# Exponents of a recurrence on ScalarE, keys first, and weight rounding placed later, in an eight-core transformer kernel

## The edit

- The products come in the order k0, k1, v0, v1, r0, r1, and each waits for its own mixed weights. The sum of the absolute weights comes after them.
- Instead of four exponents, VectorE forms two differences, d1 = (w + o) - k and d2 = (u + k) - o. ScalarE makes exp(-relu(d)) and exp(-relu(-d)) of each, with two Relu and two Exp activations.
- The sums wait for the first pair of exponentials, and for the second pair where they need it. The first half's output follows the second half's sums.
- The ternary rounding and its scales come after the recurrence: w1 between the two normalizations, w2 after them. The small products with the second normalization's bias come after the first half of the hidden layer.
- The first modulation weights and the identity are loaded by ScalarE's queue, not SyncE's.
- Of the identity products before the second half's output product, 14 are left of 27.

```diff
-        KVR = [("k", 0), ("r", 0), ("r", 1), ("k", 1), ("v", 0), ("v", 1)]
+        def wkv_difference(which):
+            return arr(2 + which)[:, SEQ:2 * SEQ]
+        KVR = [("k", 0), ("k", 1), ("v", 0), ("v", 1), ("r", 0), ("r", 1)]
...
@@ sync
-            sp.dma_start(wmod[:, 0], wmod_in[0]).then_inc(s("ld_first"), 16)
-            sp.dma_start(ident[:], ident_in).then_inc(s("ld_first"), 16)
...
@@ tensor
-            pe.wait_ge(s("abs_sum"), 2)
-            pe.matmul(ps[:, 6, 0:2], ones[:], small[:, 0:2], start=True, stop=True).then_inc(s("abs_mm"), 1)
-            pe.wait_ge(s("mixed"), 6)
             pe.wait_ge(s("mod_ready"), 1)
-            pe.wait_ge(s("abs_read"), 1)
             for which, c in KVR:
+                bank, j = ps[:, KVR_BANK[which, c], :], "kvr".index(which)
+                pe.wait_ge(s("mixed"), 2 * j + 2)
                 pe.wait_ge(s("hT"), NCH * LN["a0"] + c + 1)
...
+            pe.wait_ge(s("abs_sum"), 2)
+            pe.wait_ge(s("kvr_read"), kvr_done["k", 1])
+            pe.matmul(ps[:, 5, 0:2], ones[:], small[:, 0:2], start=True, stop=True).then_inc(s("abs_mm"), 1)
...
                 if c:
-                    idle(pe, 7, 27)
+                    idle(pe, 7, 14)
                 pe.wait_ge(s("wkv"), c + 1)
...
-            pe.wait_ge(s("ternary"), 2)
+            pe.wait_ge(s("ternary"), 1)
             pe.wait_ge(s("hT"), NCH * (LN["in0"] + 1))
-            for j in range(4):
-                last = pe.matmul(ps[:, 3, 0:1], w(0, "w2")[:, j * C:(j + 1) * C], col("ln2_b", j),
-                                 start=(j == 0), stop=(j == 3))
-            last.then_inc(s("b2_mm"), 1)
-            pe.wait_ge(s("w2_scaled"), 1)
...
             hidden(0)
+            pe.wait_ge(s("ternary"), 2)
+            for j in range(4):
+                last = pe.matmul(ps[:, 3, 0:1], w(0, "w2")[:, j * C:(j + 1) * C], col("ln2_b", j),
+                                 start=(j == 0), stop=(j == 3))
+            last.then_inc(s("b2_mm"), 1)
+            pe.wait_ge(s("w2_scaled"), 1)
             outputs("b0", out_b0, amid=True)
...
@@ scalar
+            act.dma_start(wmod[:, 0], wmod_in[0]).then_inc(s("ld_first"), 16)
+            act.dma_start(ident[:], ident_in).then_inc(s("ld_first"), 16)
             act.wait_ge(s("ld_cols"), 16)
...
-            def wkv_exponentials(c):
-                for i, k in enumerate((0, 1, 3, 2)):
-                    act.wait_ge(s("wkv_in"), 4 * c + i + 1)
-                    x = wkv_temp(k)[:, tok(c)]
-                    act.activation(x, x, ACT.Exp).then_inc(s("wkv_exp"), 1)
-            for n in range(4):
-                kvr_copy(n)
-            wkv_exponentials(0)
+            def wkv_weights(c, which):
+                of = 4 * c + 2 * which
+                x = wkv_difference(which)[:, tok(c)]
+                plus, minus = (wkv_temp(2 * which + k)[:, tok(c)] for k in ((1, 0), (0, 1))[which])
+                act.wait_ge(s("wkv_in"), 2 * c + which + 1)
+                act.activation(plus, x, ACT.Relu).then_inc(s("wkv_relu"), 1)
+                act.activation(minus, x, ACT.Relu, scale=-1.0).then_inc(s("wkv_relu"), 1)
+                act.wait_ge(s("wkv_relu"), of + 1)
+                act.activation(plus, plus, ACT.Exp, scale=-1.0).then_inc(s("wkv_exp"), 1)
+                act.wait_ge(s("wkv_relu"), of + 2)
+                act.activation(minus, minus, ACT.Exp, scale=-1.0).then_inc(s("wkv_exp"), 1)
+            kvr_copy(0)
+            kvr_copy(1)
+            wkv_weights(0, 0)
+            kvr_copy(2)
+            wkv_weights(0, 1)
+            kvr_copy(3)
+            wkv_weights(1, 0)
+            wkv_weights(1, 1)
             for n in range(4, 6):
                 kvr_copy(n)
-            wkv_exponentials(1)
...
@@ vector
-                dve.scalar_tensor_tensor(out=x0, in0=before, scalar=wdecay, in1=after, op0=ALU.add,
+                dve.scalar_tensor_tensor(out=wkv_difference(0)[:, part], in0=before, scalar=wdecay, in1=k[:, part], op0=ALU.add,
                                          op1=ALU.subtract).then_inc(s("wkv_in"), 1)
-                dve.tensor_tensor(x1, k[:, part], after, ALU.subtract).then_inc(s("wkv_in"), 1)
-                link(dve.scalar_tensor_tensor(out=x2, in0=k[:, part], scalar=u, in1=before, op0=ALU.add, op1=ALU.max))
-                dve.scalar_tensor_tensor(out=x3, in0=k[:, part], scalar=u, in1=x2, op0=ALU.add, op1=ALU.subtract
-                                         ).then_inc(s("wkv_in"), 1)
-                dve.wait_ge(s("wkv_in"), 4 * c + 3)
-                dve.tensor_tensor(x2, before, x2, ALU.subtract).then_inc(s("wkv_in"), 1)
+                dve.scalar_tensor_tensor(out=wkv_difference(1)[:, part], in0=k[:, part], scalar=u, in1=before, op0=ALU.add,
+                                         op1=ALU.subtract).then_inc(s("wkv_in"), 1)
...
             for c in range(NCH):
                 wkv_exponents(c)
-            for c in range(NCH):
-                wkv_sums(c)
+            wkv_sums(0)
+            wkv_quotient(0)
+            wkv_sums(1)
+            wkv_output(0)
+            wkv_quotient(1)
+            wkv_output(1)
             modulations(1, slice(1, 4), 6)
+            ternary_scales()
+            layernorm("b0", "a0")
+            ternary(0, "w1")
+            layernorm_turned("in0", 0)
+            ternary(1, "w2")
...
@@ gpsimd
                 pool.wait_ge(s("wkv_num"), c + 1)
+                pool.wait_ge(s("kvr_read"), kvr_done["r", c])
                 x = wkv_temp(0)[:, tok(c)]
```

More of the change, by code:

```diff
@@ L778, in _ @@
             layernorm("a0")
-            pe.wait_ge(s("abs_sum"), 2)
-            pe.matmul(ps[:, 6, 0:2], ones[:], small[:, 0:2], start=True, stop=True).then_inc(s("abs_mm"), 1)
-            pe.wait_ge(s("mixed"), 6)
             pe.wait_ge(s("mod_ready"), 1)
-            pe.wait_ge(s("abs_read"), 1)
             for which, c in KVR:
+                bank, j = ps[:, KVR_BANK[which, c], :], "kvr".index(which)
+                pe.wait_ge(s("mixed"), 2 * j + 2)
                 pe.wait_ge(s("hT"), NCH * LN["a0"] + c + 1)
-                bank, j = ps[:, KVR_BANK[which, c], :], "kvr".index(which)
                 pe.matmul(bank, arr(0)[:, (2 * j) * C:(2 * j + 1) * C], h_chunk(c), start=True, stop=False)
@@ L789, in _ @@
                           stop=True).then_inc(s("kvr_mm"), 1)
+            pe.wait_ge(s("abs_sum"), 2)
+            pe.wait_ge(s("kvr_read"), kvr_done["k", 1])
+            pe.matmul(ps[:, 5, 0:2], ones[:], small[:, 0:2], start=True, stop=True).then_inc(s("abs_mm"), 1)
             pe.wait_ge(s("ld_w13"), 64)
-            pe.wait_ge(s("kvr_read"), kvr_done["r", 1])
+            pe.wait_ge(s("kvr_read"), kvr_done["v", 0])
             modulations(range(1, 4), 6)
@@ L1436, in _, with ternary_scales, ternary @@
             dve.tensor_scalar(small[:, 17:18], small[:, 16:17], -1.0, None, ALU.mult)
[L1437 to L1444, removed]
+            def ternary_scales():
+                dve.wait_ge(s("abs_mm"), 1)
+                link(dve.tensor_scalar(small[:, 2:4], ps[:, 5, 0:2], 1.0 / (H1 * C), 1e-5, ALU.mult, ALU.max))
+                link(dve.reciprocal(small[:, 4:6], small[:, 2:4]))
+                link(dve.reciprocal(small[:, 6:8], small[:, 4:6]))
+            def ternary(k, name):
                 x = w(0, name)
@@ L1462, in wkv_exponents @@
                 before, after = o_[:, part], o_[:, 1 + c * CH:1 + (c + 1) * CH]
-                x0, x1, x2, x3 = (x[:, part] for x in (t0, t1, t2, t3))
                 dve.wait_ge(s("kvr_read"), kvr_done["k", c])
@@ L1479, in wkv_sums @@
                 x0, x1, x2, x3, x4, y_ = (x[:, part] for x in (t0, t1, t2, t3, wkv_tv, y))
-                dve.wait_ge(s("wkv_exp"), 4 * (c + 1))
+                dve.wait_ge(s("wkv_exp"), 4 * c + 2)
                 dve.wait_ge(s("kvr_read"), kvr_done["v", c])
@@ L1484, in wkv_sums @@
                 link(dve.tensor_tensor_scan(q_[:, past], x0, x1, q_[:, c * CH:c * CH + 1] if c else 0.0, ALU.mult, ALU.add))
+                dve.wait_ge(s("wkv_exp"), 4 * c + 4)
                 link(dve.tensor_tensor(x0, x2, p_[:, part], ALU.mult))
@@ L1489, in wkv_sums, with wkv_quotient, wkv_output @@
                 link(dve.tensor_tensor(x2, x2, x3, ALU.add))
-                link(dve.reciprocal(x1, x2))
+            def wkv_quotient(c):
+                link(dve.reciprocal(t1[:, tok(c)], t2[:, tok(c)]))
+            def wkv_output(c):
+                part = tok(c)
                 dve.wait_ge(s("wkv_tr"), c + 1)
-                dve.tensor_tensor(y_, x0, x1, ALU.mult).then_inc(s("wkv"), 1)
+                dve.tensor_tensor(y[:, part], t0[:, part], t1[:, part], ALU.mult).then_inc(s("wkv"), 1)
             for c in range(NCH):
                 wkv_exponents(c)
-            for c in range(NCH):
-                wkv_sums(c)
-            modulations(1, slice(1, 4), 6)
+            wkv_sums(0)
[4 more added lines that the diff above has]
+            wkv_output(1)
+            modulations(1, slice(1, 4), 6)
```

(5 more changed lines are left out.)

## The program it belongs to

```python
k = einsum(x * mix_k + xx * (1 - mix_k), W_key)      # xx: x of the token before
v = einsum(x * mix_v + xx * (1 - mix_v), W_value)
r = einsum(x * mix_r + xx * (1 - mix_r), W_receptance)
w = -exp(time_decay)

def step(carry, kv_t):                               # over the tokens
    p, q, o = carry
    kt, vt = kv_t
    no = maximum(o, u + kt)
    A, Bc = exp(o - no), exp(u + kt - no)
    y = (A * p + Bc * vt) / (A * q + Bc)
    no2 = maximum(w + o, kt)
    A2, B2 = exp(w + o - no2), exp(kt - no2)
    return ((A2 * p + B2 * vt, A2 * q + B2, no2), y)
attention = einsum(sigmoid(r) * wkv, W_output)

def ternary_quant(w):                                # for w1 and w2
    scale = 1.0 / clip(mean(abs(w)), 1e-5)
    return clip(round(w * scale), -1.0, 1.0) / scale

h = layer_norm(x, ln1_g, ln1_b)
h = gelu(h @ ternary_quant(w1).T + b1)
out = layer_norm(h, ln2_g, ln2_b) @ ternary_quant(w2).T + b2
```

## The kernel as it stood

| what | before |
|---|---|
| time, median of 3 runs (lowest to highest) | 612.4 us (602.42 to 632.29) |
| the profiled execution's own time | 604.4 us |
| its span on the slowest core, 7 | 602.6 us |
| spans of the 8 cores | 590.2 to 602.6 us |
| busy share of the span: TensorE, VectorE, ScalarE, GpSimd | 85%, 64%, 40%, 10% |
| busy from 29.40 to 43.50 us: TensorE, VectorE, ScalarE, GpSimd | 4.10, 13.82, 4.00, 4.58 us |
| busy from 43.50 to 54.50 us: TensorE, VectorE, ScalarE, GpSimd | 9.40, 10.79, 0.69, 1.65 us |
| granted TensorE clock in 0 to 29.4, 29.4 to 43.5, 43.5 to 54.5 us | 1.00, 0.68, 0.78 |
| granted TensorE clock of cores 0 to 3, cores 4 to 7 (medians) | 0.920, 0.895 |

### Profiler output for the unedited kernel

The page is one execution under the profiler, slowest core; times in us unless marked ns, Lnnn a source line. Parts: engine busy times, 40 slices in busy tenths (PEclk is TensorE's granted clock), DMA queues, the critical chain, the costliest instruction groups (busy, mean ns, idle before and its releaser), DMA issues.

```text
span 602.6 us, 9481 instructions; the slowest of 8 cores (590.2 to 602.6 us)
## 1 busy us (share of the span) xinstructions
PE 510.9 (85%) x3780; PEld 264.7 (44%) x3780; DVE 388.7 (64%) x785; ACT 242.1 (40%) x362; POOL 58.0 (10%) x100
## 2 busy tenths in 40 slices
PE   3838678899977889999998889999977578999986
PEld 2427455577355444343334554444436222333334
DVE  5899574753564777777731265546579498999703
ACT  3420342330031344665776332222222305878872
POOL 1031201110000100000000000000005000010100
PEclk9968899877876578889988789999998776999998
DMA  7500002806129800000000609000003837000000
GB/s 213 145 1 0 2 0 70 298 2 118 27 82 182 153 6 2 2 2 4 1 2 3 211 16 240 4 0 0 1 18 105 225 70 125 3 3 1 2 2 10
DMA packets 23922, 35.42 MB, mean 59 GB/s; under 512 B 2862, under 2 KB 16886, under 8 KB 23598
## 3 DMA queue, kind: packets, MB, share of 16 engines
q1 hardware_dynamic: 23878, 34.82, 23.3%
HBM read 27.39 MB, written 7.27 MB: 58 GB/s over the span
## 4 chain that ended last, share of the span: by engine, by line
PE 53%; DVE 21%; issue 8%; ACT 7%; DMA 6%; SPq 2%; POOL 2%; POOLq 0%; ACTq 0%; DVEq 0%
PE ps L693 10%; PE ps L675 5%; PE ps L940 5%; PE ps L949 5%; PE ps L650 5%; PE ps L951 5%; DVE mcol L1283 4%; ACT work L1105 4%; PE ps L899 3%; DMA ks<-kd 3%; DMA kd<-work 2%; PE ps L705 2%; DVE stats L1344 2%; PE ps L886 2%; DVE xn L1355 2%
## 5 line engine op out<-in xcount | busy, mean ns | idle before, releaser
L1283 DVE TENSOR_REDUCE mcol<-ps 128x2 f32<-128x1024 f32 (+3 forms) x160 | 165.0, 1062 | 45.7 <-PE ps L634 25.1
L1105 ACT ACTIVATE work<-ps 128x1024 f32<-128x1024 f32 (+3 forms) x160 | 141.7, 898 | 78.9 <-PE ps L634 42.4
L693 PE MATMUL ps<-work 128*32 128x256 f32 (+2 forms) x1216 | 96.5, 395 | 4.6 <-ACT xn L1087 4.1
L650 PE MATMUL ps<-ks,qs 48*128 48x512 bf16 (+4 forms) x320 | 63.2, 398 | 11.7 <-DVE mcol L1283 4.4
L675 PE MATMUL ps<-qs,ks 51*128 51x256 bf16 (+2 forms) x448 | 61.9, 321 | 3.9 <-DMA qs<-mpart 1.7
L592 PE MATMUL ps<-ident 128*128 128x128 f32 x400 | 54.8, 302 | 0.5 <-ACT work L1076 0.5
L592 PEld LDWEIGHTS ps<-ident 128*128 128x128 f32 x400 | 53.5, 218 | 2.8 <-issue 2.7
L1757 POOL TENSOR_TENSOR rstd<-var,mhalf 128x4 f32<-128x4 f32 (+1 forms) x21 | 21.7, 1033 | 255.5 <-DVE var L1350 213.2
L675 PEld LDWEIGHTS ps<-qs,ks 51*128 51x128 bf16 (+1 forms) x448 | 17.0, 95 | 66.6 <-issue 43.9
L1623 DVE TENSOR_TENSOR work<-work,ps 128x512 f32<-128x512 f32 x32 | 21.9, 686 | 32.6 <-PE ps L951 29.4
L1227 ACT ACTIVATE work<-ps 128x512 f32<-128x512 f32 x32 | 18.9, 597 | 58.4 <-PE ps L949 58.4
(11 more groups left out here) (258 smaller groups left out, 632.6 us busy)
## 6 DMA issues: line engine op xcount, KB each, us to landing
work<-gates SPq DMA_DIRECT2D x22, 256.0 KB, 7.7
work<-in_vpad SPq DMA_DIRECT2D x2, 2048.0 KB, 11.0
w<-in_w SPq DMA_DIRECT2D x1, 3072.0 KB, 19.1
kd<-work SPq DMA_DIRECT2D x6, 384.0 KB, 3.4
ks<-kd SPq DMA_DIRECT2D x12, 192.0 KB, 5.5
ks<-kd SPq DMA_DIRECT2D x6, 384.0 KB, 8.4
kd<-work SPq DMA_DIRECT2D x6, 256.0 KB, 3.4
work<-in_wmod SPq DMA_DIRECT2D x1, 1152.0 KB
```

The costliest lines, as they stand in the source:

```text
L650: last = pe.matmul(ps[:, 2 * a.buffer[use] + half, 0:keys], q_stack(a, qt // a.otiles)[rows, at, qt % a.otiles * P:(qt % a.otiles + 1) * P ...
L693: last = pe.matmul(ps[row:row + STRIP, AV_BANK, lo:hi], v[:, unit // a.maps, kt + j, sl], pslots[:, k % PSLOTS, sl % HALVES, j * a.qwidth ...
L1105: act.activation(pslots[:, k % PSLOTS, :, f:CH], ps[:, buffer:buffer + 2, f:CH], ACT.Exp).then_inc(s(n + "_exp"), 1)
L1283: dve.tensor_reduce(columns[:, i % 2, :, duo, qt % a.otiles, pc], ps[:, buffer:buffer + 2, 0:keys], AX.X, ALU.max).then_inc(s(n + "_mx"), 1)
```

## Expected

VectorE was taken as nearly always busy from 17 to 54 us, with TensorE waiting. Gains of 3.0 + 6.2 + 0.8 - 0.7 = 9.3 us off about 604 gave likeliest 595 us, 8 times in 10 between 588 and 607.

## Timing with the edit

Change in run time: -1.0%.

The kernel after took 602.9 us in the median of 22 runs (590.5 to 625.8), the kernel before 606.9 us over 22 runs (596.0 to 632.3). The ratio of after to before is 0.990, 95% interval 0.985 to 0.995: 1.0% faster, or about 6.3 us of 604. The medians and ranges hold runs in which one die ran at a lower clock; the ratio leaves them out.

A forecast was written before the change was run, and what follows sets the result against it.

The forecast's parts named there:

- The forecast for this term: Exponents, first scan to first product of the sums: 11.0 us would become 4.8, a gain of 6.2 us.
- ScalarE's 16 operations instead of 8: Part of the strongest way to 606 us: with the receptance copies at their end, these hold VectorE back 5 us more.
- VectorE waited for the last exponentials: Before the change, within the 11.0 us from first scan to first sums product, VectorE makes both halves' exponents, then waits.
- The earlier first products: Start of the kernel: first products can start near 14.2 us instead of 17.17, a gain of 3.0 us.
- The second queue's price: Loads at the start: modulation weights on a second queue compete with the tokens' load, costing an estimated 0.7 us.
- The sums "stay": Recurrence sums, 32.66 to 54.49 us: they keep their 22 us, and their end sets when the rest starts.
- The feed-forward block: Feed-forward: 1.0 us of small TensorE products leaves the chain, the first rounding gives back about 0.2; net 0.8 us.

## Review

### Why the prediction was right in its direction and too high in its size

The forecast was a gain of 9.3 us, 1.5% of 604, within 2%, with the kernel at 595 us; measured were a gain of 1.0% (0.5 to 1.5%), about 6.3 us, and a median of 602.9 us. The forecast of the gain was half as high again as the gain.

**Main cause of the gain.** VectorE's work between the first key and the first sum was cut: four exponents per half became two differences, and ScalarE makes the ramps and exponentials. The first scan to the first reciprocal went from 17.9 to 12.15 us. With the four exponents back alone it took 17.1 us, so 5.0 of the 5.8 us are this. The other 0.8 stayed with the rest of the change in place; 0.6 of them lie between the two scans, the second of which no longer waits for its keys. The addition behind the recurrence then came at 56.9 us (56.8 before, 52.1 after), and the kernel was at 0.996 of before (0.992 to 0.9998) rather than 0.990 (0.985 to 0.995); these two intervals overlap, so it is the times of the stages in the profiles that show the cause.

The forecast for this term was 6.2 us and 5.8 were measured, but the reasoning was right only in part. It let the first product of the sums wait for one scan, one difference, four ScalarE operations and the copy of the values, 4.8 us. Measured were 5.24 us, and it is VectorE that sets them: both scans and all four differences stand ahead of that product in its queue. On core 5 the last of them ends at 25.77 us and the product starts at 25.70 us (neighbouring rows overlap a little), while the copy of the values had ended at 25.19 us:

```profile
24.61 0.58 ACT L1154 ACTIVATE work<-ps 128x512 f32<-128x512 f32 x1
...
25.03 0.74 DVE L1483 SCALAR_TENSOR_TENSOR work<-work,cols 128x512 f32<-128x512 f32 x1
25.70 0.68 DVE L1492 TENSOR_TENSOR work<-work 128x512 f32<-128x512 f32 x1
```

So ScalarE's 16 operations instead of 8 did not hold VectorE back. The forecast also said that VectorE waited for the last exponentials before. The trace of before has no such wait. The first half's exponentials had ended at 30.29 us, and VectorE was busy until the product started, with a difference that took 1.75 in place of 0.69 us while GpSimd's product ran beside it:

```profile
30.92 1.27 POOL L1769 TENSOR_TENSOR work<-work 128x512 f32<-128x512 f32 x1 [19.78 <-ACT work L1149]
30.98 1.75 DVE L1474 TENSOR_TENSOR work<-work 128x512 f32<-128x512 f32 x1
...
32.66 0.68 DVE L1482 TENSOR_TENSOR work<-work 128x512 f32<-128x512 f32 x1
```

**The earlier first products.** The forecast said 3.0 us. From the landing of the tokens to the first key product the change takes 6.9 us in place of 9.7, which is 2.8: right.

**The second queue's price.** The forecast said 0.7 us; this term was mis-sized. The tokens' statistics start at 9.4 in place of 7.6 us, 1.8 us later. With these two loads put back behind the tokens alone, they start at 7.6 again, and the first scan comes at 19.1 rather than 20.7 us. (The other four profiled kernels with two queues start them at 8.8 to 9.2 us, so the price is 1.2 to 1.8 us.) About half of what the earlier products gained was paid here. The loads that were made earlier were not on the chain.

**The sums "stay".** The forecast let the recurrence end and everything behind it start at once, as before. The sums did nearly stay (15.0 and 15.3 us from the first reciprocal to the end), but this step failed at their end: the gap to the addition to the tokens grew from 1.9 to 3.7 us, and the term was missing from the sum. The change moves the first half's output behind the second half's sums. On core 5, TensorE's product of it then starts at 44.0 us, and the 14 identity products behind it start at 45.9 us and run at a granted clock of 0.50 up to 48 us and of 1.00 from there. The second half's product, ready at 47.93, waits behind them in TensorE's queue until 50.03. With the first half's output made early again, and the 27 identity products of before, it starts 0.06 us behind the recurrence and the gap is 1.7 us; the addition comes at 49.5 rather than 52.1 us, of which 0.4 us are an earlier start in that execution, and the kernel is at 0.986 of before (0.983 to 0.988). Removing the padding alone shortens the gap by 0.6 us only, to 3.1, for then the clock stays at 0.50 and the product takes 2.08 us in place of 1.02. The 0.3 us by which the sums themselves grew go with GpSimd's products. Its product with the first half's receptances waits for their copies, which now come last, and starts at 33.97 us. Its product for the second half (35.20 to 36.46 us) then runs beside VectorE's first product of that half, which takes 1.02 in place of 0.68 us. No run changed this alone.

**The feed-forward block.** The forecast said 0.8 us, 1.0 from the bias products less 0.2 for the rounding; 1.2 were measured, and that they are close is in part luck. From the last transpose to the first hidden product it takes 0.9 us in place of 1.8, which is 0.9 us for the bias products. The rounding seems to take back about 0.1 us: from the addition to that transpose, the cores that met no low clock take 13.5 us, and 13.4 before. The rest goes with the place of the low clock, which the forecast had not. Before, the granted clock fell to 0.50 in the first hidden products on all eight cores; after, it did so on two cores only, and there the stretch takes 45.9 us, against 44.4 to 45.0 us on the six cores where the low clock came earlier, between 58 and 65 us. With the bias products put back ahead of them, four cores still ran the hidden products at full pace, so what moves the low clock is open.

Summed: 2.8 + 5.8 - 1.8 - 0.3 - 1.8 + 1.2 = 5.9 us by stretches, 6.4 by the mark at the end of layer 0. The forecast's 9.3 exceeds it chiefly by two things, 1.1 us of the load and 1.8 us of the handover.

### What to carry to other kernels

When an order of work changes, look again at every filler that was timed to the old order: padding in an in-order queue is free only if it ends before the data does, so compare its end with the end of what the next real instruction waits for (here 50.03 against 47.93 us; 47.1 against 47.8 us where the padding started 7 us sooner). Of exponents such as a - max(a, b) and b - max(a, b), one difference on the busy engine is enough, and the rest can be made by a ramp and an exponential on the engine with slack: with d = b - a they are -relu(d) and -relu(-d). Start early only what the chain waits for: here 448 KB that nobody needed yet, fetched beside the tokens, made these land 1.2 to 1.8 us later.

### What was not expected of the hardware

The same instructions of one kernel take different times on different cores, by where a stretch of low clock falls. From the addition behind the recurrence to the last addition of layer 0, cores of one execution took 44.4 to 46.9 us in the kernel without the 14 identity products, and 46.9 to 51.0 us in the kernel with the second normalization's bias products put back ahead of the hidden layer. In the latter case core 0 had a granted clock of 0.81 from 60.5 to 63.5 us and from 73.5 to 84 us, a level between 0.50 and 1.00, while core 2 had 1.00 from 66.4 to 79 us. An effect of 1 us on one core's trace in this stretch is therefore no evidence, which is why medians over eight cores are used here.

ScalarE's dependent pairs cost no wait: Relu, Relu, Exp and Exp of 128x512 follow each other at 0.52 us, each Exp reading what the Relu two instructions earlier wrote, though one such operation alone is shown as 0.62 us. The rows are of core 5 of the kernel after:

```profile
22.53 0.62 ACT L1163 ACTIVATE work<-work 128x512 f32<-128x512 f32 x1
23.05 0.62 ACT L1164 ACTIVATE work<-work 128x512 f32<-128x512 f32 x1
23.57 0.62 ACT L1166 ACTIVATE work<-work 128x512 f32<-128x512 f32 x1
24.09 0.62 ACT L1168 ACTIVATE work<-work 128x512 f32<-128x512 f32 x1
```
